# Two pipelined state-space blocks on one core: earlier input projections, Silu read from PSUM, attention products on VectorE

## The edit

The statistics and group moments of an image's input are computed in the pass before, at steps 42 to 46, and its input is loaded earlier for that. Normalisation moves to step 0 and the fills to steps 0 to 2. The convolutions are spread over steps 3, 5, 7 and 10, in the order x0, BC, x1, x2, with the im2col buffers in another place. Silu is applied where ScalarE reads the convolution from PSUM; each of the four reads is followed by a reload of the exponent and logarithm table. The separate Silu pass falls away. The small dt work (softplus, cumulative sums) moves from steps 9 to 13 to steps 3 to 8, and the chunks start at slot 13 instead of 14. The attention product of a chunk is one VectorE instruction over all 12 heads that reads C·B from PSUM; the copy to `cbt` and GpSimd's two products fall away. All eight projection tiles of the second block are made in the same pass; two of them were made in slots 0 and 1 of the next.

```diff
-FILL_AT = (4, 4, 5, 5, 6, 6, 6, 7, 7)
-CONV_ORDER = (0, 1, 3, 2)
-CONV_AT = (8, 9, 10, 11)
-IM_AT = (8, 9, 10, 12)
+FILL_AT = (0, 0, 1, 1, 1, 1, 2, 2, 2)
+FILL_COPY_AT = (0, 0, 1, 1, 2, 2, 2, 3, 3)
+CONV_ORDER = (0, 3, 1, 2)
+CONV_AT = (3, 5, 7, 10)
+IM_AT = (2, 3, 4, 7)
-SSD_AT = 14
+SSD_AT = 13
-P1_AT = (4, 4, 5, 8, 9, 10)
+P1_AT = (4, 4, 5, 7, 7, 8, 9, 10)
+EARLY_AT = 42
...
             def copy_conv(n, u):
...
-                for q in range(2):
-                    for h in range(2):
-                        ins = nc.scalar.activation(xs[m][r, h * HALF:(h + 1) * HALF], bank[CONV_BANKS[u][q]][r0, :], ACT.Identity,
-                                                   bias=bias[r0, m:m + 1])
+                for h in range(2):
+                    for q in range(2):
+                        if m < XM:
+                            ins = nc.scalar.activation(xs[m][r, t], bank[CONV_BANKS[u][q]][r0, :], ACT.Silu, bias=bias[r0, m:m + 1])
+                        else:
+                            ins = nc.scalar.activation((bs, cs_)[q][0:NS, t], bank[CONV_BANKS[u][h]][r, :], ACT.Silu,
+                                                       bias=cb[r, XM:XM + 1])
+                    ins.then_inc(conv_done.sem, 1)
+                nc.scalar.preload_act_table_set(EXP_LN)
...
-                if s == 10:
+                if s == 4:
                     act.wait_ge(dtx_ready.sem, dtx_ready.at(n, 1))
...
-            def attention(n, c, h0, h1):
-                pool.wait_ge(row_exp.sem, row_exp.at(n, NRB * c + h1 // HPB))
-                pool.wait_ge(cbt_copied.sem, cbt_copied.at(n, c + 1))
-                a = att[:, c % 2, h0:h1, :]
-                nc.gpsimd.tensor_tensor(a, a, bc(cbt[:, c % 2, :].unsqueeze(1), [P, h1 - h0, Q]),
-                                        ALU.mult).then_inc(att_ready.sem, 1)
+            def attention(n, c):
+                dve.wait_ge(row_exp.sem, row_exp.at(n, NRB * (c + 1)))
+                dve.wait_ge(cb_ps.sem, cb_ps.at(n, c + 1))
+                a = att[:, c % 2, :, :]
+                nc.vector.tensor_tensor(a, a, bc(bank[B_CBT][:, 0:Q].unsqueeze(1), [P, NH, Q]), ALU.mult).then_inc(att_ready.sem, 1)
...
+            def loaded_stats(n, step):
+                dve.wait_ge(x_loaded.sem, x_loaded.at(n, 32))
+                for h in range(2):
+                    channel_stats(xa, 0, P, h)
+                    ins = channel_stats(xb, 1, CB_, h)
+                step(ins)
+                channel_moments()
...
             def first_block_later(n, s, step, par, again):
-                if s == 0:
-                    dve.wait_ge(x_loaded.sem, x_loaded.at(n, 32))
...
+                c = chunk_at(s, 2)
+                if c >= 0:
+                    attention(n, c)
                 c = chunk_at(s, SSD_LAST)
+                if c >= 0:
...
+                    residual(n, c, par)
...
+                    if more and s == EARLY_AT:
+                        loaded_stats(b + 2, early)
+                    if more and s == EARLY_AT + 2:
+                        group_deviation(b + 2, 0, early)
+                    if more and s == EARLY_AT + 3:
+                        group_variance(b + 2, 0)
...
             def b_by_c(n, c):
...
-                    pe.wait_ge(cbt_copied.sem, cbt_copied.at(n, c))
+                    pe.wait_ge(att_ready.sem, att_ready.at(n, c))
```

More of the change, by code:

```diff
@@ L62 @@
 FILLS = 9
-FILL_AT = (4, 4, 5, 5, 6, 6, 6, 7, 7)
-CONV_ORDER = (0, 1, 3, 2)
-CONV_AT = (8, 9, 10, 11)
-IM_AT = (8, 9, 10, 12)
+FILL_AT = (0, 0, 1, 1, 1, 1, 2, 2, 2)
[3 more added lines that the diff above has]
+IM_AT = (2, 3, 4, 7)
+IM_FILLS = (2, 6, 4, 9)
 CONV_BANKS = ((6, 7), (4, 5), (6, 7), (4, 5))
+BC_CONV = 1
 PW = W + 1
@@ L96 @@
 BC_STORE_AT, MID_STORE_AT, LAST_STORE_AT = 5, 6, 8
+OUT_AT = 19
 SLOTS_DU, DRING, WRING, HRING, CRING = 4, 3, 2, 3, 6
@@ L268, in build @@
         yzt = part(2 * DI).rearrange("p (a m q) -> p a m q", a=2, q=Q)
-        im = ssd[:, 0:4 * IML].rearrange("p (s k d) -> p s k d", k=2, d=IML)
-        imb = ssd[:, 4 * IML:4 * IML + 2 * IMB].rearrange("p (k d) -> p k d", d=IMB)
+        im = [ssd[:, o:o + 2 * IML].rearrange("p (k d) -> p k d", d=IML) for o in (6 * HALF, 0)]
+        imb = ssd[:, 6 * HALF + 2 * IML:6 * HALF + 2 * IML + 2 * IMB].rearrange("p (k d) -> p k d", d=IMB)
         x1a = [sb(f"x1a{p}", [P, L]) for p in range(2)]
@@ L327, in build @@
         conv_ps = sig("conv_ps", len(CONV_ORDER))
-        conv_done = sig("conv_done", XM)
-        silu_done = sig("silu_done", 2 * XM + 4)
+        conv_done = sig("conv_done", 2 * len(CONV_ORDER))
         dtx_ready = sig("dtx_ready", 1)
@@ L343, in build @@
         cb_ps = sig("cb_ps", NCH)
-        cbt_copied = sig("cbt_copied", NCH)
         row_ps = sig("row_ps", NCH * NRB)
         row_exp = sig("row_exp", NCH * NRB)
-        att_ready = sig("att_ready", 2 * NCH)
+        att_ready = sig("att_ready", NCH)
         xw_ready = sig("xw_ready", NCH - 1)
@@ L391, in build @@
         act_steps = sig("act_steps", ACT_STEPS)
+        dve_early_steps = sig("dve_early_steps", DVE_EARLY_STEPS)
         dve_mid_steps = sig("dve_mid_steps", DVE_MID_STEPS)
@@ L405, in passes @@
         def passes(eng, run):
[L407 to L413, removed]
+            run(-1, 1, False, False, True, True)
+            run(0, 0, True, False, True, True)
+            with eng.Fori(0, (B - 4) // 2) as i:
+                run(2 * i + 1, 1, True, True, True, True)
+                run(2 * i + 2, 0, True, True, True, True)
+            run(B - 3, 1, True, True, True, True)
+            run(B - 2, 0, True, True, True, False)
+            run(B - 1, 1, True, True, False, False)
+            run(B, 0, False, True, False, False)
         nat0 = attv[:, 0:7 * C].rearrange("p (r c) -> p r c", c=C)
@@ L574, in reads, with shifted_copies @@
                         read_rows(1, g)
-            def shifted_copies(n, u):
+            def shifted_copies(n, u, scan):
                 m = CONV_ORDER[u]
[L579 to L584, removed]
+                sp.wait_ge(fill_copied.sem, fill_copied.at(n, IM_FILLS[u]))
+                if m == 1 and scan:
+                    sp.wait_ge(delta_ready.sem, delta_ready.at(n - 1, 3))
+                if m == 2:
+                    sp.wait_ge(conv_ps.sem, conv_ps.at(n, 1))
+                src, dst, w, slot = (stage[m % 2], im[m % 2], IML, m % 2) if m < XM else (bcst, imb, IMB, 2)
                 for q in range(2):
@@ L592, in traffic @@
                 for s in range(SLOTS):
-                    if end and s == END_AT[1] + END_STEPS + LEAD + 2:
+                    if end and s == OUT_AT:
                         sp.wait_ge(out_ready.sem, out_ready.at(b - 1, 4))
@@ L609, in traffic @@
                         reads(b, s, par, end)
+                    if load_next and s == PRE_AT + 2:
+                        sp.wait_ge(x1_ready.sem, x1_ready.at(b + 1, 2 * NCH))
+                        load_x(b + 2)
                     if first:
@@ L612, in traffic @@
                             if s == at:
[L613 to L617, removed]
+                                shifted_copies(b + 1, u, scan)
                 if first:
@@ L724, in first_block @@
                         scaled_x(n, c)
[L725 to L728, removed]
                 c = chunk_at(s, 4)
@@ L755, in states_by_c, with run @@
                                         ALU.mult).then_inc(hc_ready.sem, 1)
-            def run(b, par, scan, end, first):
+            def run(b, par, scan, end, first, more):
                 for s in range(SLOTS if scan or first else 2):
@@ L767, in run @@
                         first_block(b + 1, s)
+                    if more and s == EARLY_AT + 4:
+                        group_rstd(b + 2, 0)
+            group_rstd(0, 0)
             passes(pool, run)
@@ L835, in first_block @@
             def first_block(n, s, step, par, last, again):
-                for k, at in enumerate(FILL_AT):
-                    if s == at + 1:
+                for k, at in enumerate(FILL_COPY_AT):
+                    if s == at:
                         copy_fill(n, k)
                 for u, at in enumerate(CONV_AT):
-                    if s == at + 1 and CONV_ORDER[u] < XM:
+                    if s == at + 1:
                         copy_conv(n, u)
-                if s == 10:
+                if s == 4:
                     act.wait_ge(dtx_ready.sem, dtx_ready.at(n, 1))
@@ L848, in first_block @@
                     nc.scalar.activation(dtl[:, :, :], dte[:, :, :], ACT.Ln, bias=1.0).then_inc(dtl_ready.sem, 1)
-                if s == 12:
+                if s == 6:
                     act.wait_ge(csum_ready.sem, csum_ready.at(n, 1))
@@ L853, in first_block @@
                     nc.scalar.activation(wend[:, :, :], wend[:, :, :], ACT.Exp).then_inc(wexp_ready.sem, 1)
+                c = chunk_at(s, 2)
+                if c >= 0:
+                    exp_rows(n, c, 1)
                 c = chunk_at(s, 6)
@@ L875, in first_block @@
```

(78 more changed lines are left out.)

34 lines of the change are left out of this document (8 added, 26 removed).

## The computation

```python
def _L0_conv_ref(u, ...):                       # first block: chunked scan (SSD)
    zxbcdt = useq @ in_proj_w.T                 # 192 -> 384 (z) + 448 (xBC) + 12 (dt)
    dt = softplus(zxbcdt[..., 832:] + dt_bias)
    xBC = silu(depthwise_conv_3x3(xBC) + conv_b)
    # chunks of 128 tokens, 12 heads of 32; cs = cumsum(dt * A) inside a chunk
    att = (C . B) * exp(cs_i - cs_j) * dt_j, causal
    y_intra = att @ x;  states = B^T (exp(cs_end - cs) * dt * x);  y_inter = C . state * exp(cs)
    y = layernorm(y + D * x) * z
    return y @ out_proj_w.T
def _L1_conv_ref(x, ...):                       # second block: selective scan
    h = exp(delta * A) * h + (delta * x_in) * B   # 192 channels x 16 states, over 1024 tokens
    y = sum_n h * C + D * x_in
    return y @ W_out.T + b_out
x = x + _L0_conv_ref(_gn(x), ...)
x = x + _L1_conv_ref(_gn(x), ...)
```

## Where the time went without the edit

| | before |
|---|---|
| median of 3 runs | 4015.21 us |
| profiled execution / its span | 3989.59 us / 3987.8 us |
| granted TensorE clock, mean | 0.89 |
| TensorE busy (matmul) | 3274.6 us, 82% |
| VectorE busy | 2674.3 us, 67% |
| GpSimd busy | 2035.9 us, 51% |
| ScalarE busy | 1844.2 us, 46% |
| statistics of the input, one image to the next | 1932.0 to 2169.1 us |

### Profiler output for the unedited kernel

The page is one execution under the profiler, slowest core; times in us unless marked ns, Lnnn a source line. Parts: engine busy times, 40 slices in busy tenths (PEclk is TensorE's granted clock), DMA queues, the critical chain, the costliest instruction groups (busy, mean ns, idle before and its releaser), DMA issues. The chain is left out here.

```text
span 3987.8 us, 62307 instructions
## 1 busy us (share of the span) xinstructions
PE 3274.6 (82%) x20256; PEld 1864.8 (47%) x20256; DVE 2674.3 (67%) x3855; ACT 1844.2 (46%) x4475; POOL 2035.9 (51%) x1363
## 2 busy tenths in 40 slices
PE   4778888887987978888887897978888888888875
PEld 2645446363453635436363463635536354463620
DVE  1346857678585776757678575775757668575798
ACT  1425454363544536444463534535454353544542
POOL 1325546364453745546365463745546364563755
PEclk8989989898998989989898998989989898998986
DMA  3032131312213132130422213132131312313122
GB/s 64 1 94 68 68 86 34 112 62 79 81 40 112 51 107 74 67 82 33 120 62 78 81 40 112 51 106 69 48 108 33 118 63 74 82 45 101 62 73 77
DMA packets 104179, 291.11 MB, mean 73 GB/s; under 512 B 25373, under 2 KB 27020, under 8 KB 103820
## 3 DMA queue, kind: packets, MB, share of 16 engines
q1 hardware_dynamic: 103820, 286.71, 23.8%
HBM read 181.84 MB, written 39.85 MB: 56 GB/s over the span
## 5 line engine op out<-in xcount | busy, mean ns | idle before, releaser
L754 POOL TENSOR_TENSOR hc<-hst,bcrep 128x512 f32<-128x512 f32 x768 | 1187.6, 1546 | 1227.8 <-DVE hst L1247 1199.8
L710 POOL TENSOR_TENSOR ssd<-ssd,cbt 128x512 f32<-128x512 f32 (+1 forms) x256 | 585.4, 2287 | 383.8 <-ACT ssd L831 364.2
L1234 DVE TENSOR_TENSOR wr<-durep,bcrep 128x512 f32<-128x512 f32 x768 | 644.4, 839 | 65.1 <-DMA bcrep<-bc_rows 65.1
L1284 PE MATMUL bank<-hc,sel 128*32 128x512 f32 x1536 | 474.6, 701 | 104.2 <-POOL hc L754 104.2
L955 ACT ACTIVATE bank<-durep,aneg 128x512 f32<-128x512 f32 x368 | 252.0, 690 | 514.0 <-DVE hst L1247 468.5
L831 ACT ACTIVATE ssd<-bank,ncs 128x128 f32<-128x128 f32 x1536 | 432.8, 401 | 74.6 <-PE bank L1284 72.5
L1284 PE MATMUL bank<-ssd 128*128 128x32 f32 (+1 forms) x3296 | 448.0, 288 | 7.4 <-POOL ssd L710 7.4
L1247 DVE TENSOR_TENSOR_SCAN hst<-dec,wr 128x512 f32<-128x512 f32 x256 | 358.2, 1399 | 135.6 <-ACT dec L955 63.0
L1284 PEld LDWEIGHTS bank<-ssd 128*128 128x128 f32 x3296 | 397.8, 193 | 15.1 <-POOL ssd L710 10.8
L1284 PE MATMUL bank<-xna,wt0a 128*128 128x128 f32 (+3 forms) x1088 | 320.1, 398 | 76.2 <-DVE xnb L1065 76.2
L861 ACT ACTIVATE ssd<-bank,nbc,nwc 128x128 f32<-128x128 f32 x384 | 147.8, 454 | 498.8 <-PE bank L1430 498.5
(11 more groups left out here) (188 smaller groups left out, 5022.5 us busy)
## 6 DMA issues: line engine op xcount, KB each, us to landing
durep<-scratch SPq DMA_DIRECT2D x192, 512.0 KB, 3.8
bcrep<-bc_rows SPq DMA_DIRECT2D x128, 512.0 KB, 5.5
ssd<-stage SPq DMA_DIRECT2D x384, 140.4 KB, 2.9
ssd<-bcst SPq DMA_DIRECT2D x128, 74.4 KB, 2.1
xa<-in_x_dram SPq DMA_DIRECT2D x16, 512.0 KB, 5.3
scratch<-u SPq DMA_DIRECT2D x32, 256.0 KB, 2.0
scratch<-delta SPq DMA_DIRECT2D x32, 256.0 KB, 2.2
out_dram<-x1a SPq DMA_DIRECT2D x16, 512.0 KB, 5.1
```

The lines of the kernel that those rows point to most:

```text
L710: nc.gpsimd.tensor_tensor(a, a, bc(cbt[:, c % 2, :].unsqueeze(1), [P, h1 - h0, Q]), ALU.mult).then_inc(att_ready.sem, 1)
L754: nc.gpsimd.tensor_tensor(hc[:, i % CRING, :], hst[:, i % HRING, :], bcrep[:, g, 1, :], ALU.mult).then_inc(hc_ready.sem, 1)
L1234: nc.vector.tensor_tensor(wr[:, i % WRING, :], durep[:, j % SLOTS_DU, 1, :], bcrep[:, g, 0, :], ALU.mult).then_inc(w_made.sem, 1)
L1284: return nc.tensor.matmul(out, lhsT, rhs, start=start, stop=stop, skip_group_check=True)
```

## A guess before measuring

It saw the engines waiting in turn ahead of the chunks and TensorE busy 100.8 of 112 us in them. Terms netted 16 us per image, 15 to 16 times, about 250 us: 3,770 us, range 3,600 to 3,930.

## Timing with the edit

New time over old: 0.9037, so faster.

The changed kernel takes 3616.05 us (median of 4 runs, 3614.94 to 3628.9); the kernel before took 4003.86 us beside it. The ratio is 0.9037, with a 95% interval of 0.8994 to 0.9081, so the change is worth 388 us.

A forecast was written before the change was run, and what follows sets the result against it.

The forecast's parts named there:

- Slots ahead of the chunks: Slots 0 to 13, about 88 us per image: overlapping TensorE's 67 and VectorE's 48 us gives 68 to 72 us, 16 to 20 less.
- two VectorE waits that the prediction named here: In the 62 us before the chunks: 12.8 us for the softplus logarithm and 7.7 us for cumulative sums hold back the scan.
- Chunk stretch: 8 chunks, 112 us per image, TensorE busy 100.8 us: moving attention products from GpSimd to VectorE saves 0 to 5 us.
- 3.5 us of waiting per chunk: VectorE's wait for TensorE in each chunk, into which its new attention product, estimated at 2 us, was said to fit.
- one such instruction at 1.68 instead of 0.67 us: VectorE rows said to show what operations meeting GpSimd's can lose; that part was to fall, without its own price.
- Last slots: End of each image's pass: they get the statistics, some 5 us of VectorE work, costing 2 to 5 us more.
- The other side: Chunk stretch: VectorE becomes the limit, waiting before each scan, 3 us per chunk, about 4,100 us; slower by over 1%: 0.07.

## Afterwards

### Why the direction was right and the size too small

**What the change is worth, and where.** The kernel went from 4003.86 to 3616.05 us, 388 us less. The main causes are two: TensorE no longer stands still ahead of the chunks (15.7 us of idle time in one pass before, 2.9 us after), and the chunk stretch lost 10.8 us per image by the attention move. Run apart, they nearly add. Placement and Silu without the attention move took the kernel from 3997 to 3780 us (217 us); the attention move without the placement took it from 3997 to 3842 us (155 us).

**Slots ahead of the chunks: right, a little small.** The prediction said that statistics and normalisation keep TensorE waiting while VectorE works, that TensorE then works alone, and that laying the two over each other gives 16 to 20 us per image. The mean of 14 passes shows 81.4 us before and 57.7 us after, 23.7 us. In one pass TensorE's idle time there fell from 15.7 to 2.9 us, and its busy time from 63.8 to 53.6 us, as the granted clock over the stretch rose from 0.85 to 0.97 (means over parts at 2.4 GHz and parts at 1.2 GHz). Part of the 23.7 us only moved: the stretch has one slot less, since the chunks start a slot earlier, and two projection tiles are now made in the last slots. Of the two VectorE waits that the prediction named here, that for the cumulative sums went (118.5 to 0.7 us in the whole run) and that for the softplus logarithm mostly stayed (212.8 to 186.5 us), so the gain came without the latter's going. With only the convolutions put back into steps 8 to 11 the kernel took 3742.6 us, 127 us more than with them spread over steps 3 to 10; in that run the clock of the stretch was 0.83, and the convolutions ran on into the chunk stretch, which took most of the loss (5.9 of 9.0 us per pass). So more than half of the placement's gain is the spreading. The rest was not divided further among statistics, fills and dt work.

**Chunk stretch: the step that failed.** The prediction gave it 0 to 5 us per image, on the argument that the VectorE product fits into 3.5 us of waiting per chunk and that TensorE was busy most of the time. It lost 10.8 us (124.0 to 113.2 us), nearly all of it by the attention move: with that move alone it was 113.0 us long, and with the products back on GpSimd in the changed kernel 121.8 us. One thing was missing from the sum, and another was named in it but not priced.

First, the move also put the residual addition of a chunk behind the other VectorE work of its slot. Ahead of it, VectorE stood 285.7 us in all for a TensorE result, with the state update, layer normalisation, gate and scan of the slot queued behind. The prediction counted this wait as room for the new product, not as time that an order could give back; its 3.5 us per chunk were also too many, as the waits for TensorE in that stretch of the trace come to 23.5 us, 2.9 us per chunk, of which 17.3 us stood ahead of the addition (kernel before, 2013:2125):

```profile
DVE x1a L1125 <- PE bank L1284: 17.3, 7, 3.8
```

With this one move in the kernel before, that wait fell to 4.6 us, TensorE's wait for the chunk state from 124.5 to 47.4 us, and the kernel to 3894 us: 104 us, where the whole attention move gave 155. VectorE still waits for TensorE in the changed kernel, 283.7 us in all, but now in front of the chunk output, and TensorE's wait for the chunk state is 47.0 us there.

Second, GpSimd's products lengthened VectorE's instructions more than was allowed for. The prediction had seen one such instruction at 1.68 instead of 0.67 us, and gave the effect no price of its own. The VectorE product that feeds each scan unit has a median of 666 ns in each of these kernels, but a mean of 839 ns and a longest of 2790 ns before, and 678 and 1256 ns with the attention move alone. When GpSimd was given idle products of the old number and size at the old places beside the attention move, that mean rose to 968 ns, TensorE's wait for the chunk state from 42.8 to 122.2 us, and the kernel from 3842 to 3965 us. So GpSimd's load of that size costs 123 us there. With the addition late and the real products still on GpSimd the kernel took 3894 us, 71 us less than with the idle products: that difference holds the cost of the new VectorE product, but also the copy of C·B, the orders of C·B and of the exponent rows, and the difference between idle and real products, and it was not divided. (104 + 123 - 71 gives the 155 us by construction and confirms nothing.) The new product itself took 1.75 us in the mean, 2 us were estimated.

The Trainium skill, page "SBUF — State Buffer", section "SBUF: two separate sides", says that VectorE and GpSimd share a pair of ports: of a VectorE instruction with two SBUF inputs and a GpSimd instruction that reads SBUF, the one that starts first holds the pair for its whole length, and the other waits. By it, an instruction that meets one of GpSimd's waits for the rest of it, and is not merely slowed. The trace agrees: in the kernel with the idle products all 193 of the scan's products that took over 800 ns began while a GpSimd instruction ran and ended 0.54 to 0.55 us after it.

**Last slots: right in sign, too small.** Forecast were 2 to 5 us more for the statistics; it was 9.5 us (34.7 to 44.2 us). The slot that the first stretch lost lies here, and the two projection tiles as well, and in one pass the granted clock of the stretch was 0.78 where it had been 0.85; how the 9.5 us divide was not tried. Because of what only moved, the first and the last stretch are better read together: 14.2 us less (23.7 - 9.5), where 11 to 18 were forecast. That part of the sum was right, and the chunk stretch is what made the total too small.

**The other side did not come.** The fear was that the product's wait for all exponent rows and C·B would hold the scans back by 3 us per chunk. VectorE waited 23.1 us in all in front of its 128 products, 0.2 us each. (The 4,100 us given for this case are a little low by the prediction's own terms: 24 us lost against 16 gained per image, 16 times over on 4015 us, are about 4,140 us.)

**Silu from PSUM** had no term of its own, and no share that these runs resolve: with Silu of the x channels as a pass of its own again the kernel took 3628 us, and the intervals of the ratios to the kernel before overlap (0.9029 to 0.9113 beside 0.8994 to 0.9081).

Together: 23.7 + 10.8 - 9.5 = 25.0 us per image where 16 were forecast, and 3616 us where 3770 were. Not tried was the residual addition put back ahead in the changed kernel; that it is worth about the same there is not shown, and rests on the two parts nearly adding.

### What to carry to other kernels

On an engine that runs in program order, a wait at the head of a step holds up everything queued behind it, so an addition that nobody needs soon goes behind the work that others wait for; this can be worth more than moving work to another engine (104 of 155 us here). Work moved off GpSimd is costed at what it did to VectorE's two-operand instructions too, by their mean and longest against the median of the same shape. Where two stretches are bound by different engines in turn, spread the one's work over the other's slots; here the granted clock of the stretch rose from 0.85 to 0.97 as TensorE's idle time in it fell from 15.7 to 2.9 us.

### What the runs showed of the hardware

256 GpSimd products of constants that no other engine read or waited for cost 123 us. They raised the mean of one VectorE product of two SBUF operands from 678 to 968 ns, with the median unchanged at 666 ns, while VectorE's 1536-element product of SBUF by PSUM in the same kernels stayed the same (1748 ns without them, 1743 ns with them). Every instance of the first that took over 800 ns started beside a GpSimd instruction and ended 0.54 to 0.55 us after it: 193 with the idle products, 126 in the kernel before and 24 with the attention move alone. Such an overlap is not always paid by VectorE: with the attention move alone 60 kept their length beside GpSimd's 384-element product, whose own mean was 1407 ns there and 1042 ns in the kernel before. Of the 128 products of SBUF by PSUM 25 ran beside an idle product for over 1 us, and all 128 took between 1739 and 1756 ns.
